# The causal mask of self-attention: matmuls that add a large negative number, or a GpSimd select that zeroes the exponentials

**Profile.** How to read it: one execution, slowest core, us unless ns; L and a number is a source line. 1 busy time by engine, 2 the same in 40 slices (tenths; PEclk the granted TensorE clock), 3 DMA queues, 4 the chain that set the end, 5 groups by cost and what they waited for, 6 DMA issues and landing times. The chain is left out here.

```text
span 4620.7 us, 106572 instructions
## 1 busy us (share of the span) xinstructions
PE 4034.0 (87%) x42180; PEld 2366.1 (51%) x42180; DVE 3270.6 (71%) x5044; ACT 2812.0 (61%) x5320; POOL 325.3 (7%) x1217
## 2 busy tenths in 40 slices
PE   3769999999999979999955999999999659978999
PEld 1524444444444458888833333333333236657998
DVE  7468888888888845555555899999999675563222
ACT  3547777777777743333344788888888624433554
POOL 3000000000000000000000000000000001110000
PEclk9879999999999979999977999999999879988999
DMA  5853333323333210000069223232332131120000
GB/s 163 272 140 55 58 55 58 53 53 62 51 54 59 41 56 1 0 0 0 3 184 243 46 53 58 49 58 52 54 59 46 42 122 42 42 77 1 0 0 19
DMA packets 276094, 286.75 MB, mean 62 GB/s; under 512 B 31236, under 2 KB 216280, under 8 KB 274776
## 3 DMA queue, kind: packets, MB, share of 16 engines
q1 hardware_dynamic: 275672, 280.86, 27.0%
HBM read 172.05 MB, written 107.52 MB: 61 GB/s over the span
## 5 line engine op out<-in xcount | busy, mean ns | idle before, releaser
L849 ACT ACTIVATE arenaA<-psum 128x512 f32<-128x512 f32 (+2 forms) x3840 | 2028.1, 582 | 690.4 <-PE psum L755 460.3
L873 DVE TENSOR_REDUCE mp<-psum 128x2 f32<-128x802 f32 x2048 | 1975.9, 991 | 258.4 <-PE psum L704 219.0
L704 PE MATMUL psum<-kst,arenaA 48*128 48x401 bf16 x4096 | 1041.8, 343 | 133.3 <-DVE mp L873 74.9
L793 PE MATMUL psum<-arenaA,arenaB 128*32 128x256 f32 x13312 | 1065.5, 391 | 59.9 <-ACT osb L857 59.8
L755 PE MATMUL psum<-arenaA,kst 51*128 51x256 bf16 (+1 forms) x6656 | 1053.8, 274 | 2.3 <-ACT arenaA L849 2.3
L755 PEld LDWEIGHTS psum<-arenaA,kst 51*128 51x128 bf16 (+1 forms) x6656 | 397.9, 96 | 633.2 <-ACT arenaA L849 562.1
L1238 PEld LDWEIGHTS psum<-arenaA,arenaB 128*128 128x128 f32 x4096 | 535.3, 191 | 45.3 <-ACT arenaB L1297 1.6
L1238 PE MATMUL psum<-arenaA,arenaB 128*128 (+1 forms) x4096 | 539.1, 274 | 0.9 <-ACT arenaB L1297 0.8
L704 PEld LDWEIGHTS psum<-kst,arenaA 48*128 48x128 bf16 x4096 | 322.9, 94 | 315.8 <-DVE mp L873 221.1
L793 PEld LDWEIGHTS psum<-arenaA,arenaB 128*32 128x32 f32 x13312 | 265.7, 108 | 397.3 <-ACT arenaA L849 219.0
L1292 ACT ACTIVATE arenaB<-psum,stat 128x512 f32<-128x512 f32 x256 | 175.9, 687 | 358.8 <-PE psum L1247 358.8
(11 more groups left out here) (166 smaller groups left out, 4145.7 us busy)
## 6 DMA issues: line engine op xcount, KB each, us to landing
kx_d<-arenaB SPq DMA_DIRECT2D x96, 400.2 KB
kst<-kx_d SPq DMA_DIRECT2D x256, 150.1 KB
kst<-kx_d SPq DMA_DIRECT2D x256, 100.1 KB
vx_d<-arenaB SPq DMA_DIRECT2D x32, 768.0 KB
arenaB<-vx_d SPq DMA_DIRECT2D x32, 768.0 KB
arenaB<-in_ctxT SPq DMA_DIRECT2D x32, 400.2 KB, 5.3
kst<-kx_d SPq DMA_DIRECT2D x256, 50.0 KB
qs_d<-arenaB SPq DMA_DIRECT2D x48, 256.0 KB, 3.5
```

The lines of the kernel that those rows point to most:

```text
L704: return pe.matmul(psum[:, bank, 0:SC], qst[rows, g, hp, qt * P:(qt + 1) * P], kst[rows, g, hp, k0:k0 + SC], start=True, stop=True)
L793: last = pe.matmul(psum[32 * j:32 * j + VC, 6, 0:T], vq[0:m, g % 2, t, j, :], pr[0:m, je, :], start=(t == 0), stop=(t == KT - 1), skip_gro ...
L849: act.activation(p_ring[0:m, grp % 4, 2 * e:2 * e + 2, 0:n], psum[0:m, t_bank(c, q, u, e), 0:2 * n].rearrange("p (j q) -> p j q", j=2), AC ...
L873: dve.tensor_reduce(mp[:, par, qt, hp:hp + 3:2, quarter], psum[:, bk:bk + 2, 0:SC], AX.X, ALU.max, negate=True).then_inc(s.s_free, 1)
```

**Starting point.**

- time, median of 3 runs (lowest, highest): 4617.96 us (4616.42 to 4627.95)
- the profiled execution's own time: 4622.37 us
- its span: 4620.7 us
- TensorE matmul busy: 4034.0 us (87%)
- VectorE busy: 3270.6 us (71%)
- ScalarE busy: 2812.0 us (61%)
- GpSimd busy: 325.3 us (7%)
- most of part a's attention (460 to 1850 us): TensorE, VectorE, ScalarE, GpSimd busy: 1284.60, 1121.88, 981.82, 90.40 us of 1390
- the stretch with part d's attention (3930 to 4310 us): the same: 319.94, 191.32, 158.26, 44.99 us of 380

**Task.**

```python
# self-attention and cross-attention side by side
att = jnp.einsum('bhqd,bhkd->bhqk', q, k) * scale
att = jnp.where(causal[None, None], att, -jnp.inf)
y = jnp.einsum('bhqk,bhkd->bhqd', jax.nn.softmax(att, axis=-1), v)
...
y = y + jnp.einsum('bhqk,bhkd->bhqd', jax.nn.softmax(attc, axis=-1), vc)    # 1601 keys of the context
...
# the attention in block_forward of the second layer: self-attention alone
scores = jnp.einsum('bhqd,bhkd->bhqk', q, k) / math.sqrt(hd)
scores = jnp.where(causal, scores, jnp.asarray(-1000000000.0, scores.dtype))
probs = jax.nn.softmax(scores, axis=-1)
attn = jnp.einsum('bhqk,bhkd->bqhd', probs, v).reshape(Bb, Tt, d) @ Wproj
```

**Change tried.** The table mask_kq goes, and with it the two matmuls that add it to the diagonal block in each half of T and pair of heads. The exponentials of a diagonal block are taken unmasked; GpSimd then writes zeros over the entries with key after query (an affine_select over all four heads, 128 x 4 x 128, in place in p_ring), twice in each quad, and PV of these two units waits for p_masked in place of p_ready. In part d the first select stands between the split of the next maxima and the copy of V, the second behind that copy; in part a both stand behind the copy.

```diff
--- before.py
+++ after.py
@@ -103,7 +103,6 @@
         ident16 = sb("ident16", [P, P], BF16)
         sel64 = sb("sel64", [P, 2, P], BF16)
         mask_qk = sb("mask_qk", [P, 2, P], BF16)
-        mask_kq = sb("mask_kq", [P, 2, P], BF16)
         upper = sb("upper", [P, P])
         ones = sb("ones", [P, P])
         rank = sb("rank", [P, TILES, E])
@@ -588,6 +587,7 @@
                 s_filled, s_free = sem(n + "_s_filled"), sem(n + "_s_free")
                 m_found, m_chain = sem(n + "_m_found"), sem(n + "_m_chain")
                 o_evac, o_chain = sem(n + "_o_evac"), sem(n + "_o_chain")
+                p_masked = sem(n + "_p_masked")
                 v_copied, v_loaded = sem(n + "_v_copied"), sem(n + "_v_loaded")
 
             s.kq_loaded = [sem(f"{n}_kq{g}") for g in range(QUADS)]
@@ -742,11 +742,8 @@
                 ps = psum[0:m, t_bank(c, q, u, e), 0:2 * n].rearrange("p (j q) -> p j q", j=2)
                 if own is not None:
                     rows = slice(64 * e, 64 * e + (ROWSM if c.cross else ROWS))
-                    pe.matmul(ps[:, hp, :], kss[rows, g, hp, own * P:(own + 1) * P], qss[rows, g, hp, own * P:T],
-                              start=(hp == 0), stop=False, skip_group_check=True)
-                    for h in range(2):
-                        last = pe.matmul(ps[:, hp, 0:P], sel64[half64, h, :], mask_kq[half64, h, :], start=False,
-                                         stop=bool(c.cross) and hp == 1 and h == 1, skip_group_check=True)
+                    last = pe.matmul(ps[:, hp, :], kss[rows, g, hp, own * P:(own + 1) * P], qss[rows, g, hp, own * P:T],
+                                     start=(hp == 0), stop=bool(c.cross) and hp == 1, skip_group_check=True)
                     if not c.cross:
                         last = pe.matmul(ps[:, hp, :], pick[half64, hp, e, :], mrow[half64, g % 2, own * P:T],
                                          start=False, stop=(hp == 1), skip_group_check=True)
@@ -776,13 +773,16 @@
             def pv_unit(q, u):
 
                 g = q % QUADS
-                pe.wait_ge(s.p_ready, q * c.NT + 2 * u + 2)
+                own, t, m, n = seg(c, u)
+                if own is None:
+                    pe.wait_ge(s.p_ready, q * c.NT + 2 * u + 2)
+                else:
+                    pe.wait_ge(s.p_masked, 2 * q + own + 1)
                 if u == 0:
                     pe.wait_ge(s.v_copied, c.nv * (q + 1))
                     if q:
                         pe.wait_ge(s.o_evac, q)
                 pr = p_ring[:, (q * c.NG + u) % 4]
-                own, t, m, n = seg(c, u)
                 for j in range(4):
                     je = j % 2 * 2 + j // 2
                     if own is not None:
@@ -1016,13 +1016,28 @@
                 pool.wait_ge(s.m_chain, 4 * q + 3)
                 pool.tensor_tensor(part(2), flat2(mr), part(1), ALU.subtract).then_inc(s.m_chain, 1)
 
+            def mask(q, own):
+
+                pool.wait_ge(s.p_ready, q * c.NT + 2 * (KT * c.cross + own) + 2)
+                diagonal = p_ring[:, (q * c.NG + KT * c.cross + own) % 4, :, 0:P]
+                pool.affine_select(out=diagonal, in_=diagonal, compare_op=ALU.is_ge, fill=0.0, base=0,
+                                   pattern=[[0, 4], [1, P]], channel_multiplier=-1).then_inc(s.p_masked, 1)
+
             m_parts(0)
             copies(0)
-            for q in range(NQ4 - 1):
-                m_parts(q + 1)
-                if q:
-                    pool.wait_ge(s.pv_done, q * c.NG)
-                copies(q + 1)
+            for q in range(NQ4):
+                if q + 1 < NQ4:
+                    m_parts(q + 1)
+                if c.self_ and not c.cross:
+                    mask(q, 0)
+                if q + 1 < NQ4:
+                    if q:
+                        pool.wait_ge(s.pv_done, q * c.NG)
+                    copies(q + 1)
+                if c.self_:
+                    if c.cross:
+                        mask(q, 0)
+                    mask(q, 1)
 
         def attn_sp(sp, c):
             s = c.at
@@ -1501,8 +1516,6 @@
                                             base=64 * h, pattern=[[-1, P]], channel_multiplier=1))
                     link(pool.affine_select(out=mask_qk[rows, h, :], in_=big[rows, :], compare_op=ALU.is_ge, fill=MASKED,
                                             base=64 * h, pattern=[[-1, P]], channel_multiplier=1))
-                    link(pool.affine_select(out=mask_kq[rows, h, :], in_=big[rows, :], compare_op=ALU.is_ge, fill=MASKED,
-                                            base=-64 * h, pattern=[[1, P]], channel_multiplier=-1))
             link(pool.memset(mpt_own[:, :, :], 0.0))
             link(pool.memset(mrow[:, :, :], 0.0))
             for hp in range(2):
```

**Estimate beforehand.** TensorE was taken to set the pace where the change acts, without gaps in stage one and partly waiting for another chain in stage four. The sum was 4618 - 32 - 14 = 4572 us, range 4545 to 4600 us.

**Effect.** The kernel now needs 0.85% less time.

The median is 4577.19 us (4568.24 to 4624.84 in 20 executions) against 4622.29 us (4616.42 to 4627.95 in 20) of the kernel before on the same chips. The ratio is 0.9915, with a 95% interval from 0.9897 to 0.9934: faster, by 45 us between the medians and 39 us between the means. The ratio goes with the means, which four long executions of the kernel after (4597 to 4625 us) pull up.

What follows compares the result with a forecast made beforehand.

Steps and rivals of the forecast that it cites:

- The total, forecast 46 us: Whole kernel: 32 us saved in the first stage and 14 us in the fourth; faster was given 0.86.
- Part a, forecast 32 us: First stage, self-attention units: TensorE's blocks run without gaps; about 0.6 us x 64 quads = 38 us, counted as 32.
- the wait that was named: First stage: some of the 38 us would be waited away at VectorE further on, leaving 32 us.
- Part d, forecast 14 us: Fourth stage: only the half after the output transposes counts, 0.22 us x 64 quads = 14 us.
- The selects, forecast 0.6 us each and covered: GpSimd, two a quad behind the maxima split: 0.6 us each, covered before PV; rival over 1.5 us, 4695 us; slower 0.07.

**Why the prediction was right: a mask matmul costs time only where nothing longer runs beside it.**

**The main cause of the outcome.** TensorE no longer runs 2048 small mask matmuls, and they mattered only where TensorE sets the pace and nothing longer runs on its other rows. Part a became 32.0 us shorter (1335.4 to 1303.4 us), part d 16.6 us (320.3 to 303.7 us). The selects that replace them cost nothing that can be measured: added to a kernel that kept all its matmuls, they gave a ratio of 1.0007 (0.9997 to 1.0018).

**The total, forecast 46 us, measured 45 us between the medians.** The closeness is in part luck. The two parts of the kernel gave 48.6 us in the profile; the stretch behind part d took 6.8 us back and the one between parts a and c 1.6 us, and neither was in the sum. The forecast started from 4618 us, the median of 3 executions, where 20 executions gave 4622 us; so it landed at 4572 us against 4577 us.

**Part a, forecast 32 us, measured 32.0 us; partly luck.** The sum was 0.6 us a quad, or 38 us, cut to 32 us for what would be waited away at VectorE. A quad is four heads of one batch element; its diagonal blocks are two units of keys, each in two halves with four mask matmuls. The four halves, in order, were put at 0.22, 0.22, 0.15 and 0 us. Over the 64 quads TensorE's block with the first half went from 0.72 to 0.50 us on average, the block with the second and third from 0.72 to 0.49 us, that with the last from 1.22 to 1.11 us; with the matmuls of the last two halves left in place the middle block took 0.62 us. So the halves brought 0.22, 0.10, 0.13 and 0.11 us. The second was put at about twice what it brought and the last at nothing, though it brought 0.11 us: two errors that cancel. Together that is 0.56 us a quad, or 36 us, of which the part kept 32 us. A few us were lost, as forecast, but not by the wait that was named. TensorE's score matmuls waited 25.3 us for VectorE before and after, VectorE waited 32 us less for TensorE (110.6 to 78.7 us), and TensorE's idle time stayed at 85 to 86 us. Where those 4 us went no row shows.

**Part d, forecast 14 us, measured 16.6 us.** The claim was that only four of sixteen matmuls a quad count, those of the half that follows the output transposes, since elsewhere TensorE waits for the chain VectorE, GpSimd, transpose, copy, or runs equally long score steps on its other rows. At full clock 16 quads took 81.4 us before, 77.8 and 77.9 us in the two runs that left out only these four, and 77.0 us without all sixteen. So the four brought 0.22 us a quad, exactly their price in the sum, or 14 us. The other twelve were put at nothing and brought some 0.06 us a quad, or 3 to 4 us; an equal price for each matmul would have given them three quarters of the gain. The rest went into waiting, as claimed: TensorE's matmuls waited 28 us in all for other engines in part d before, 28 us with the twelve in place and 43 us after, and the longest wait grew from 0.5 to 0.7 us. The whole parts hide the share of the twelve (304.1 and 306.1 us with them, 303.7 us without), because the granted clock was at half for 10 us at the start and 3.4 us in the middle of the part in the kernel after, and for less than 1 us and some 5 us at the start in the two runs with the twelve.

On the ground of both claims, matmuls on different rows of the array that run side by side, the Trainium skill says in "TensorE: Matmul & The Clock Gate", "Part 3: Packing small matmuls — row/col tiling", that they overlap with starts a few ns apart. The trace agrees, as far as its steps of 10 ns show it: a score step began at 4020.69 us and a T step on the other rows at 4020.70 us. The Trainium skill has on the same page, in "Back-to-back issue gap", N / 2.4 + 2.5 ns for an isolated matmul at full clock, 56 ns for 128 columns, and about 81 ns in a stream with weight loads. The mask matmuls started 60 ns apart (4065.45 and 4065.51 us), close to the first figure.

**The selects, forecast 0.6 us each and covered: measured 0.635 us and covered.** In the quad of part a looked at, the first one ended 0.44 us before the PV that needs it. A kernel with neither matmuls nor selects took 1302.3 us in part a against 1303.4 us, and its 16 quads of part d at full clock 77.0 us against 77.0 us. In part d the last split of the maxima was done before the select began, by the order in which they are written. Over the span only three matmuls (1.1 us in all) and six weight loads (3.3 us) are seen waiting for a select.

**What the prediction left out: the clock.** It had no term for TensorE's granted clock, and this is where the kernel after has its spread, 4568 to 4625 us where the kernel before stays within 12 us. Its four longest executions had a mean granted clock of 0.928 to 0.939, the other sixteen 0.944 to 0.948. With the change in part d alone one execution had the clock at 0.50 of full speed, 1.2 GHz, for 112 us inside part d, after 114 us of the same work at full clock in which TensorE had been busy 96.94 us. The part took 339.7 instead of 303.7 us. In the kernel without any mask on the T side it came too, again for 112 us, and part d took 335.9 us. In the kernel after it came for 3.4 us.

So all three profiled kernels without the sixteen mask matmuls of a quad in part d fell inside it, and none of the five that kept all or twelve of them. All executions together point the same way: 7 of 35 of the first kind were 20 us or more above the median of their kernel, and none of 64 of the second kind (58 with all sixteen, 6 with twelve) more than 8 us. The selects are not needed for it, as the kernel without them fell too. What stays unshown is which property matters. TensorE was busy about 43 of 50 us at full clock in the first kind and 45 in the second, and its longest waits were 0.7 and 0.5 us; no run changed one without the other, and six executions with twelve kept are few.

The Trainium skill says in "TensorE: Matmul & The Clock Gate", "A second HAM failure mode: psum-queue depth-cycling", that many short idle times of TensorE between groups of matmuls can make its clock go down and up again. The traces agree in part: the clock fell in a loop whose waits of TensorE were below 1 us each, and in the kernel after it went down and up again within 3.4 us, but in the other two it stayed low for 112 us while TensorE was busy almost without a gap (111.5 and 111.0 us).

**What stays open.** The stretch behind part d was 6.8 us longer in the profile after. It was 501.5 us with the change in part a alone and 507.3 us where all matmuls stayed and only selects were added, so it does not follow the matmuls taken from part d. It goes with the granted clock in the 100 us behind that part: 0.64 in the kernel before and with the change in part a alone, where it took 501.5 to 501.6 us, and 0.56 to 0.59 in the six kernels that changed anything in part d, where it took 505.3 to 508.4 us. Why the clock differs there was not found.

**What to carry to other kernels.**

Count a removed instruction only where its engine ends last: here four of sixteen matmuls a quad gave some four fifths of part d's gain, and the test was to put the other twelve back. Compare such runs over a stretch at the same granted clock: over the whole part the other twelve seemed to be worth nothing, as the clock had been lower in the kernel without them. A cheap engine with idle time can take over a mask at no cost if its instruction stands behind what others wait for in its queue and ahead of a consumer that runs later anyway; the free time is read between the end of its input and the start of its reader. Where TensorE is left with many small waits, look at the granted clock over several executions and not in one: one fall of the clock cost 32 to 36 us, twice the gain of that part.

**What the runs showed of the hardware that was not expected.**

TensorE's granted clock fell to half in the midst of a steady loop, in two traces for 112 us each and in a third for 3.4 us, and the two long falls made the loop 32 to 36 us longer. Seven of 35 executions of these kernels were 20 us or more longer than their median. An affine_select on GpSimd over 128x512 f32 in place, with a pattern of four times 128, took 635 ns, where one of 64x128 from f32 to bf16 took 288 ns: by these two the step from 128 to 512 elements a partition costs about 0.9 ns an element, an estimate, since they also differ in type and partitions.
